# Five groups picked and five gathered, with the first ids spread by TensorE

**Profile.** One profiled execution on the slowest core, in us unless ns is written; L12 is line 12 of the kernel. 1 busy time (PEld: TensorE's weight loads), 2 busy tenths in 40 slices (PEclk: granted clock), 3 DMA queues, 4 the chain that ended last, 5 costly groups with the idle time before them and its releaser, 6 DMA issues.

```text
span 122.5 us, 3394 instructions; the slowest of 8 cores (119.1 to 124.2 us)
## 1 busy us (share of the span) xinstructions
PE 107.2 (87%) x1488; PEld 59.1 (48%) x1488; DVE 83.4 (68%) x95; ACT 53.1 (43%) x59; POOL 38.0 (31%) x36
## 2 busy tenths in 40 slices
PE   6939969989780499999999999999999999999691
PEld 4514434545340225465555555544555565458570
DVE  1069992899900836935978878896999999842201
ACT  2169898779990009989999211000000000011110
POOL 0620898334421444641633442533330000000000
PEclk9995999999999555799999999999999999999999
DMA  3999999999999999810000000000000000000000
GB/s 50 269 201 292 346 229 338 362 187 303 225 173 209 160 323 388 294 39 16 5 11 11 5 11 5 11 5 16 5 5 5 0 0 5 3 5 0 0 0 0
DMA packets 5846, 13.83 MB, mean 113 GB/s; under 512 B 1480, under 2 KB 2632, under 8 KB 5576
## 3 DMA queue, kind: packets, MB, share of 16 engines
q1 hardware_dynamic: 4368, 12.55, 37.6%
q0 software_dynamic: 1024, 0.53, 2.7%
q10 hardware_dynamic: 440, 0.55, 1.9%
HBM read 13.62 MB, written 0.00 MB: 111 GB/s over the span
## 4 chain that ended last, share of the span: by engine, by line
PE 76%; ACT 8%; issue 8%; DMA 5%; DVE 2%; SPq 0%; DVEq 0%; ACTq 0%
PE t_ps L430 27%; PE h_ps L479 21%; PE picked_ps L419 15%; DMA wide<-in_pick_ids 5%; ACT hot L285 5%; PE t_ps L434 5%; PE t_ps L553 3%; ACT hot L288 2%; PE t_ps L516 2%; PE t_ps L419 2%; DVE hid L403 1%; PE t_ps L531 1%; DVE ln_rstd L399 0%; DVE hid L405 0%; PE t_ps L524 0%
## 5 line engine op out<-in xcount | busy, mean ns | idle before, releaser
L361 DVE TENSOR_TENSOR u<-t_ps,x_cols 128x1024 f32<-128x1024 f32 x50 | 58.0, 1212 | 11.4 <-PE t_ps L430 5.8
L235 POOL DMA_INDIRECT x_rows<-in_table,index x32 | 37.8, 1183 | 52.0 <-DMA x_rows<-in_table,index 25.9
L430 PE MATMUL t_ps<-x_cols,w_sb 32*128 32x256 f32 x360 | 35.6, 419 | 6.1 <-issue 5.2
L430 PEld LDWEIGHTS t_ps<-x_cols,w_sb 32*128 32x128 f32 x360 | 21.8, 191 | 20.3 <-issue 15.7
L285 ACT ACTIVATE hot<-wide,early_sb 128x1024 f32<-128x1024 int32 x22 | 25.0, 1138 | 14.2 <-DMA wide<-in_pick_ids 13.0
L419 PE MATMUL picked_ps<-hot,tables_sb 128*32 128x256 f32 x368 | 25.2, 402 | 3.2 <-DVE hot L342 2.2
L479 PE MATMUL h_ps<-u,dw 128*16 128x256 f32 x400 | 27.9, 394 | 0.0
L342 DVE TENSOR_SCALAR hot<-wide,early_sb 128x1024 f32<-128x1024 int32 x32 | 21.9, 753 | 6.6 <-DMA wide<-in_pick_ids 6.6
L288 ACT ACTIVATE hot<-hot 128x1024 f32<-128x1024 f32 x22 | 23.3, 1059 | 0.7
L419 PEld LDWEIGHTS picked_ps<-hot,tables_sb 128*32 128x32 f32 x368 | 13.0, 115 | 14.4 <-issue 6.7
L479 PEld LDWEIGHTS h_ps<-u,dw 128*16 128x16 f32 x400 | 9.9, 98 | 14.9 <-issue 6.9
(11 more groups left out here) (35 smaller groups left out, 19.5 us busy)
## 6 DMA issues: line engine op xcount, KB each, us to landing
wide<-in_pick_ids SPq DMA_DIRECT2D x6, 512.0 KB, 7.4
tables_sb<-in_pick_tables SPq DMA_DIRECT2D x6, 320.0 KB, 27.6
dw<-in_dense_w SPq DMA_DIRECT2D x4, 304.0 KB
w_sb<-in_w_pairs SPq DMA_DIRECT2D x1, 1216.0 KB
tables_sb<-in_pick_tables SPq DMA_DIRECT2D x4, 256.0 KB, 10.9
w_sb<-in_w_pairs SPq DMA_DIRECT2D x1, 960.0 KB
w_sb<-in_w_pairs SPq DMA_DIRECT2D x1, 704.0 KB
consts_sb<-in_consts SPq DMA_DIRECT2D x1, 562.0 KB
```

The costliest lines, as they stand in the source:

```text
L235: pool.indirect_dma_start(x_rows[:, j, n, :], None, table, bass.IndirectOffsetOnAxis(ap=index[:, j, n:n + 1], axis=0),).then_inc(gathered[ ...
L361: nc.vector.tensor_tensor(u[:, n % U_RING], t_ps[:, bank:bank + 2], x.to_broadcast([128, 2, 2, PER_CORE]), ALU.mult).then_inc(u_ok, 1)
L430: return nc.tensor.matmul(t_ps[:, bank, k, :], w_sb[rows, at:at + ROW], x_cols[rows, a, :], start=True, stop=True)
```

**Timings so far.**

| | before |
|---|---|
| time, median of 3 runs (us) | 127.65 (127.33 to 128.59) |
| profiled execution's own time (us) | 126.63 |
| its span, slowest core (us) | 124.2 |
| spans of the eight cores (us) | 119.1 to 124.2 |
| PE busy | 107.2 us, 87% |
| DVE busy | 83.4 us, 68% |
| ACT busy | 53.1 us, 43% |
| POOL busy | 38.0 us, 31% |
| read from HBM | 13.62 MB |

**Computes.**

```python
e = jnp.stack([tbl_0[ids[:, 0]], ..., tbl_39[ids[:, 39]]], axis=1)   # 2048 x 40 x 32
xi, xj = x[:, idx_i, :], x[:, idx_j, :]                              # 780 pairs i < j
t = jnp.einsum('bpe,pef->bpf', xi, W)
p = jnp.einsum('bpf,bpf->bp', t, xj)
h = p @ dense_w + dense_b                                            # 780 -> 16
z = (h - mu) * rsqrt(var + 1e-3) * gamma + beta
h = relu(concat([z, dense_ctx]) @ W_top1 + b_top1)                   # 32 -> 512
h = relu(h @ W_top2 + b_top2)                                        # 512 -> 256
y = h @ W_top3
```

**Change tried.** One group less is picked and one more gathered, so 44 blocks are left and 40 gathers, and the gathered groups are 3, 5, 7, 8 and 9 instead of 4, 6, 8 and 9. The gathers from the thirteenth on are 1.25 multiplies apart instead of 1.7. The ids of the first three picked groups come as one load of 128 x 256; TensorE lays each row over all partitions by a product with a one-hot column, and ScalarE and VectorE copy the result into `wide`. Ids and tables of the fourth picked group are loaded ahead of the second part of W, those of the fifth ahead of the third.

```diff
-KINDS = "PPPPGPGPGG"
+KINDS = "PPPGPGPGGG"
-PICKED = (..., (38, 39, 4, 5), (7, 8, 9, 10), (13, 15, 16, 18))
+PICKED = (..., (38, 39, 4, 5), (7, 8, 9, 10))
-PICK_V = (8, 8, 8, 10, 10, 10)
+PICK_V = (8, 8, 8, 10, 10)
-MAKERS = ("VVAVVVAV", "VVAVAVVV", "VVAVVAVV",
-          "AVVVVVVAAV", "VVVAVAVVAV", "AAAAAAAAAA")
+MAKERS = ("VVVAVVAV", "VVAVAVVV", "VVVAAVVA",
+          "VVVVVAVVVV", "VAAAAAAAAA")
-PICKED_BY = [16, 27, 34, 37, 37, 44, 46, 49, 49, 51, 51, 54, ...]
-VECTOR_AT = [0 x19, 1 x6, 2, 2, 2, 4, 4, 4, 4]
+PICKED_BY = [16, 27, 31, 34, 38, 38, 41, 42, 44, ...]
+VECTOR_AT = [0 x18, 1 x5, 2, 2, 2, 3]
+SPREAD = 3
+SPREAD_AT = (0, 4, 10)
-PACE = 1.7
+PACE = 1.25
-WARM_START = 5
+WARM_START = 2

+def spread_bank(g, r):
+    return 2 * (g % 2) + r // 2
+def spread_row(g, r):
+    return 2 * (g // 2) + r % 2

 # SyncE
 sp.dma_start(index[:, :, :], ids).then_inc(index_in, 16)
-load_wide(sp, 0)
-load_wide(sp, 1)
+sp.dma_start(ids_raw[:, :], first_ids).then_inc(ids_in, 16)
 load_table(sp, 1)
-load_wide(sp, 2)
 load_table(sp, 2)
 load_w(0)
+for g in range(SPREAD, WIDE_RING):
+    load_wide(sp, g)
+    load_table(sp, g)
+load_w(1)
 load_dw(slice(0, DW_EARLY), dw_in)
-load_w(1)
-load_wide(sp, 3)
-load_table(sp, 3)
-load_w(2)
-for g in (4, 5):
+for g in range(WIDE_RING, PG):
     sp.wait_ge(hot_used, PICK_AT[g - WIDE_RING + 1])
     load_wide(sp, g)
     load_table(sp, g)
-    if g == 4:
-        load_w(3)
-        load_dw(slice(DW_EARLY, None), dw_late_in)
+    if g == WIDE_RING:
+        load_w(2)
+load_dw(slice(DW_EARLY, None), dw_late_in)
+load_w(3)

 # TensorE
+def spread_ids(g):
+    for r in range(SLOTS):
+        weights, rows = only_row(g, r)
+        part = nc.tensor.matmul(t_ps[:, spread_bank(g, r), r % 2, :], weights, rows, start=True, stop=True)
+        if r % 2:
+            part.then_inc(spread_mm, 1)
+pe.wait_ge(ids_ok, 1)
+pe.wait_ge(early_in, 16)
+spread_ids(0)
+spread_ids(1)
 for d in range(DUOS):
     for g, v in BLOCKS[PICKED_BY[d - 1] if d else 0:PICKED_BY[d]]:
+        if v == 4 and g + 2 < SPREAD:
+            pe.wait_ge(spread_act, act_spreads(g))
+            pe.wait_ge(spread_dve, g + 1)
+            spread_ids(g + 2)
         pick(g, v)
+    if d == 0:
+        pe.wait_ge(spread_act, act_spreads(SPREAD - 1))
+        pe.wait_ge(spread_dve, 2)

 # ScalarE
+def spread_out(g):
+    for half in range(1 if g < 2 else 2):
+        act.wait_ge(spread_mm, 2 * g + half + 1)
+        nc.scalar.activation(wide[:, g, 2 * half * PER_CORE:2 * (half + 1) * PER_CORE], spread_ps(g, half), ACT.Copy)\
+          .then_inc(spread_act, 1)

 # VectorE
+dve.wait_ge(ids_in, 16)
+nc.vector.tensor_copy(ids_row[:, :], ids_raw[:, :]).then_inc(ids_ok, 1)
+def spread_out(g):
+    dve.wait_ge(spread_mm, 2 * g + 2)
+    nc.vector.tensor_copy(wide[:, g, 2 * PER_CORE:], spread_ps(g, 1)).then_inc(spread_dve, 1)
```

More of the change, by code:

```diff
@@ L29 @@
 PICKED = ((2, 3, 12, 17), (19, 24, 32, 33), (34, 35, 36, 37),
-          (38, 39, 4, 5), (7, 8, 9, 10), (13, 15, 16, 18))
+          (38, 39, 4, 5), (7, 8, 9, 10))
 GATHERED = tuple(f for f in range(FIELDS) if not any(f in fields for fields in PICKED))
@@ L39 @@
 BLOCKS = [(g, v) for g in range(PG) for v in range(PICK_V[g])]
-MAKERS = ("VVAVVVAV", "VVAVAVVV", "VVAVVAVV",
-          "AVVVVVVAAV", "VVVAVAVVAV", "AAAAAAAAAA")
+MAKERS = ("VVVAVVAV", "VVAVVAVV", "VVVAAVVA",
+          "VVVVVAVVVV", "VAAAAAAAAA")
 TURNS = PER_CORE // 32
@@ L54 @@
 FIRST = [min(n for n, p in enumerate(PAIRS) if s in p[1:]) // 2 for s in range(GROUPS)]
-PICKED_BY = [16, 27, 34, 37, 37, 44, 46, 49, 49, 51, 51, 54, 54, 54, 54, 54, 54, 54, 54, 54, 54, 54, 54, 54, 54]
-VECTOR_AT = [0, 0, 0, 0, 0, 0, 0, 0, 0, 0, 0, 0, 0, 0, 0, 0, 0, 0, 0, 1, 1, 1, 1, 1, 1, 2, 2, 2, 4, 4, 4, 4]
+PICKED_BY = [16, 27, 31, 34, 38, 38, 41, 42, 44, 44, 44, 44, 44, 44, 44, 44, 44, 44, 44, 44, 44, 44, 44, 44, 44]
+VECTOR_AT = [0, 0, 0, 0, 0, 0, 0, 0, 0, 0, 0, 0, 0, 0, 0, 0, 0, 0, 1, 1, 1, 1, 1, 2, 2, 2, 3]
 DIAG = ((((0, 0), (0, 1), (0, 2), (1, 3)), ((3, 0), (2, 1), (2, 2), (2, 3))),
@@ L115, in hots_made, with tower @@
     return sum(maker(*b) == maker(g, v) for b in BLOCKS[:block_no(g, v) + 1])
-def tower(nc, ids, pick_ids, pick_tables, early, dense_ctx, table, w_pairs, dense_w, consts, w2, out):
+def tower(nc, ids, first_ids, pick_ids, pick_tables, early, dense_ctx, table, w_pairs, dense_w, consts, w2, out):
     ctx = ExitStack()
@@ L127, in tower @@
         index = sb("index", [128, GG, TURNS], I32)
-        early_sb = sb("early_sb", [128, GG + 4 * V_MAX])
+        early_sb = sb("early_sb", [128, GG + 4 * V_MAX + SLOTS])
+        ids_raw = sb("ids_raw", [128, PER_CORE], I32)
+        ids_row = sb("ids_row", [128, PER_CORE])
         x_rows = sb("x_rows", [128, GG, TURNS, EMB])
@@ L155, in tower, with only_row @@
         base = early_sb[:, 0:GG]
+        def only_row(g, r):
+            rows = slice(32 * spread_bank(g, r), 32 * spread_bank(g, r) + 32)
+            at = GG + 4 * V_MAX + spread_row(g, r)
+            return early_sb[rows, at:at + 1].to_broadcast([32, 128]), ids_row[rows, :]
         def row_of(g, v, sign):
@@ L185, in hid2_ps, with spread_ps @@
             return t_ps[:, M1 + m, 0, :]
-        index_in, early_in = sem("index_in"), sem("early_in")
+        def spread_ps(g, half):
+            bank = 2 * (g % 2) + half
+            return t_ps[:, bank, :, :].rearrange("p k n -> p (k n)")
+        index_in, early_in, ids_in = sem("index_in"), sem("early_in"), sem("ids_in")
+        ids_ok, spread_mm, spread_act, spread_dve = sem("ids_ok"), sem("spread_mm"), sem("spread_act"), sem("spread_dve")
         gathered = [sem(f"gathered{k}") for k in range(AHEAD)]
@@ L209, in group_ok, with wait_wide, act_spreads @@
             return (pick_ok, PICK_S.index(s) + 1) if KINDS[s] == "P" else (cols_ok, GATHER_S.index(s) + 1)
+        def wait_wide(engine, g):
+            if g < SPREAD:
+                engine.wait_ge(spread_act, act_spreads(g))
+                engine.wait_ge(spread_dve, min(g + 1, 2))
+            else:
+                engine.wait_ge(wide_in[g], 16)
+        def act_spreads(g):
+            return sum(1 if n < 2 else 2 for n in range(g + 1))
         def load_wide(queue, g):
@@ L279, in hots @@
                 n = block_no(g, v)
-                act.wait_ge(wide_in[g], 16)
+                wait_wide(act, g)
                 if n >= HOT_RING:
@@ L302, in _ @@
             act.wait_ge(early_in, 16)
-            copied = 0
+            def spread_out(g):
[3 more added lines that the diff above has]
+                      .then_inc(spread_act, 1)
+            copied = spread = 0
             for g, v in BLOCKS:
@@ L307, in _ @@
                     continue
+                while spread < SPREAD and block_no(g, v) >= SPREAD_AT[spread]:
+                    spread_out(spread)
+                    spread += 1
                 while copied < PG and block_no(g, v) >= PICK_AT[copied + 1] + 4:
@@ L338, in hots @@
                 n = block_no(g, v)
-                dve.wait_ge(wide_in[g], 16)
+                wait_wide(dve, g)
                 if n >= HOT_RING:
@@ L386, in _ @@
                   .then_inc(index_ok, 1)
+            def spread_out(g):
+                dve.wait_ge(spread_mm, 2 * g + 2)
+                nc.vector.tensor_copy(wide[:, g, 2 * PER_CORE:], spread_ps(g, 1)).then_inc(spread_dve, 1)
+            spread = 0
             for d in range(DUOS):
                 for at, b in zip(VECTOR_AT, [b for b in BLOCKS if maker(*b) == "V"]):
+                    while at == d and spread < 2 and block_no(*b) >= SPREAD_AT[spread]:
+                        spread_out(spread)
+                        spread += 1
                     if at == d:
@@ L619 @@
         "pick_tables": pick_tables,
-        "early": np.concatenate([base, rows[0], -rows[0], rows[1], -rows[1]], axis=1),
+        "early": np.concatenate([base, rows[0], -rows[0], rows[1], -rows[1],
+                                 np.tile(np.eye(32, SLOTS, dtype=np.float32), (4, 1))], axis=1),
         "table": all_rows,
@@ L634 @@
         dense = dense.reshape(2 * DENSE, QUARTERS, QUARTER).transpose(1, 0, 2).reshape(128, QUARTER)
+        first = np.zeros((128, PER_CORE), np.int32)
+        for g in range(SPREAD):
+            for r, f in enumerate(PICKED[g]):
+                first[32 * spread_bank(g, r) + spread_row(g, r)] = ids[:, f]
         in_maps.append({f"in_{k}": v for k, v in {
-            "ids": np.ascontiguousarray(rows_of), "pick_ids": np.ascontiguousarray(picked),
+            "ids": np.ascontiguousarray(rows_of), "first_ids": first, "pick_ids": np.ascontiguousarray(picked),
             "dense_ctx": np.ascontiguousarray(dense), **shared}.items()})
@@ L642 @@
     out = nc.dram_tensor("out", (QUARTERS, QUARTER), F32, kind="ExternalOutput").ap()
-    tower(nc, aps["ids"], aps["pick_ids"], aps["pick_tables"], aps["early"], aps["dense_ctx"], aps["table"], aps["w_pairs"],
```

(1 more changed line is left out.)

**Estimate beforehand.** Transfers were taken to bound the early part, VectorE the steady part. From duo 4 at 46 us, 64 us plus 4.7, 0.4 and 1, less 2.5, gave 67.5 and an end at 113.5; predicted time 117 us, range 112.5 to 121.5.

**After the run.** The edit cost 9.9% of the run time.

The change made the kernel slower: 140.51 us (median of 4 runs, 139.79 to 144.65) against 127.49 us, a ratio of 1.099 with a 95% interval of 1.088 to 1.110. Ratios and intervals leave out slow runs, here that of 144.65 us. The profiled execution took 139.79 us, its slowest core 138.0. It was predicted at 117.

The account below looks back on a forecast made before the run.

Parts of the forecast that it names:

- the first pair of multiplies (duo 0) at about 25.5 us: Start of the multiplies: stays near 25.5 us, as the eighth gather was expected issued near 21 us again.
- 88 us from there to the end: From duo 0 near 25.5 us to the end at 113.5; its last part, from duo 4 at 46 us, takes 67.5.
- the denser pace at 1 us: Late part of the kernel, up to its end: the last gather's wait adds 1 us.
- the eighth gather issued near 21 us: Ahead of the first multiply: issued at 21.88 us before, expected near 21 again, so duo 0 stays near 25.5 us.
- The comparisons were expected near 6 us: Start of the kernel: ids of three groups go through TensorE, comparisons start 3 us sooner; the gain doesn't reach the multiplies.
- The sixteenth gather: Ahead of duo 4: landed near 45 us, a new VectorE wait of some 3 us, duo 4 at 46 us.
- The strongest way to the other side: Gathers crawl among bulk loads, duo 0 at 32 us, duo 4 at 58, TensorE at half clock: about 129 us; slower: 0.03.

**Why the prediction was wrong.**

Predicted were 117 us with 112.5 to 121.5 around it; 140.5 were measured. The sum had two parts: the first pair of multiplies (duo 0) at about 25.5 us, and 88 us from there to the end (113.5 in all). On the slowest core both missed: duo 0 started at 39.05 us (+13.5), and the rest took 98.95 us (+11).

**Main cause: the late gathers, issued back to back, hold up cores 0 to 3.** The prediction priced the denser pace at 1 us, a last gather a little late. It didn't ask what runs of three and four gathers do to the engines beside them. In the kernel after, VectorE of cores 0 to 3 stands idle ahead of multiplies for up to 3.3 us at a time, 3.3 to 12.3 us in sum, with a releaser the profile can't name; on cores 0 and 3 the waits after 60 us each fall on a run of gathers and end 0.9 to 1.3 us after it. TensorE starves with it and is then at half clock for a stretch: 16 sum matmuls took 1.91 us instead of 1.06. From duo 0 to the end these cores took 94.5 to 100.5 us, cores 4 to 7 86.7 to 86.9. On core 2 these waits are 3.3 us of the 7.7 that it took longer than cores 4 to 7; the rest wasn't taken apart. With 24 of the 40 gathers left out and nothing else changed, the kernel took 128.6 us instead of 140.5 and all eight cores 85.4 to 86.5 from duo 0 on. With all 40 gathers kept but, from the seventeenth on, never more than two on their way, it took 133.2 us and the difference between the dies went from duo 0 on. So 7.3 of these 11.9 us come back by spacing the gathers alone. And the kernel before, with the pace set from 1.7 to 1.25 alone, got the same waits on cores 0 to 3 and became 2.5% slower. What passes between GpSimd and VectorE or TensorE in such a wait, and why on one die only, was not settled.

**The landing of the eighth gather had no term of its own.** This is the step that lost the gain on all other cores. The prediction had the eighth gather issued near 21 us, "again", and concluded that duo 0 stays near 25.5. That left 4.5 us for the rows to land and be transposed, and no row was read for it. In the kernel before, the eighth gather was issued at 21.88 us on the slowest core, and the eleventh, which waits for its rows, started at 29.06 after a wait for them: they had landed near 29 us, and nothing ahead of duo 0 needed them. After the change the transpose of these rows stands ahead of duo 0. With the gathers started early again, the eighth was issued at 19.8 to 22.8 us, as forecast, and its rows were transposed at 27.6 to 33.9; duo 0 followed at 28.0 to 34.3, 7.2 us later in the mean than before. That is more than half of the 12.9 us by which duo 0 slipped. Duo 0 doesn't use these rows; whether their transpose behind duo 0 would have brought it back was not run.

**The issue was late as well: 20.6 to 34.8 us.** The diff had the reason in plain sight: in VectorE's queue the conversion of the 128 KB of ids stands ahead of the sum that the gathers wait for, so the first gather moved from 3.3-3.9 to 6.0-7.3 us. With the two swapped, duo 0 started 5.8 us sooner in the mean, no core had a long gather (next paragraph), and the kernel took 135.2 us.

**A gather could grow from some 1.2 to over 6 us, and this was not in the sum at all.** On five of eight cores the fourth gather started at 15 to 17 us, inside a run of comparisons on VectorE, and ended 0.8 to 1.2 us after the first gap in that run (core 0: the run ends at 21.93, the gather at 23.13). On the three other cores it passed, in 1.1 to 1.3 us; on core 3 it did so inside a run of 14 comparisons like the others. The Trainium skill, SBUF — State Buffer, section "Who interferes with whom", says that GpSimd and a VectorE instruction in a mode of two ports exclude each other, with tensor_scalar among those that can enter one, and that a VectorE instruction outside these modes with at most one SBUF input doesn't contend. The trace agrees in direction: 6.31 us and 1.1 to 1.3 beside comparisons, 0.94 beside multiplies. That it is this lock was not tested by a run, and why a gather is held over some nine comparisons on five cores and over one or two on three others is open. By the same rule the waits on cores 0 to 3 would be something else: the multiplies read PSUM and one SBUF operand, and their mean is 1216 ns, 1212 before; it is the idle time ahead of them that grew.

**The wait for the eighth gather was thought to cost only itself.** It costs more, since it stands in VectorE's queue ahead of comparisons that TensorE needs. TensorE stood idle for 12.3 us on the slowest core, and its clock fell meanwhile to 0.50, where it was from 38 to 44 us.

**The comparisons were expected near 6 us, 3 us sooner; they began at 8.6 to 10.0 us, against 7.1 to 9.9 before.** On the slowest core the ids landed only at 6.65 us, and their conversion, TensorE's products and the copies took until 9.96. The way through TensorE gained nothing. The prediction hung no part of its time on this gain.

**What was right.** The loads shrank from 13.62 to 11.14 MB, and the steady part was worth what was forecast wherever the stalls didn't reach: 88 us were predicted from duo 0 to the end, cores 4 to 7 took 86.8, against 96.1 to 99.0 on the same cores before. This saving of about 11 us was eaten on these cores by a duo 0 that came 11 to 16 us later, so they ended within a few microseconds of before (123.4 to 127.9 against 120.0 to 124.2). The sixteenth gather, for which a new wait of 3 us ahead of duo 4 was forecast, made none: its transpose stood at 56.58 us on core 0, the rows had landed by then, and duo 4 came at 58.97, not at 46. With the table starts added first and 24 gathers left out, the kernel took 121.8 us, just above the predicted range though it did less work; duo 0 then still started at 29.5 to 34.3 us, not at 25.5. The strongest way to the other side that the prediction named, gathers that crawl, a late duo 0 and half clock behind the waits, at 129 us, did happen (duo 0 at 37.2 us in the mean, 32 in that case); the loss on cores 0 to 3 was missing from it.

**What to carry to other kernels.**

Before moving a gathered operand ahead of the first use, follow the chain to its first gather through every queue it passes: a wait put one line too high in VectorE's program cost 5 us here. Follow it to the landing too: take the time when the rows are there from whatever waits for them in the old trace, not from the row of the issue (21.88 us against 29 here). A wait in an in-order queue costs what all instructions behind it would have fed, so don't put the wait for the slowest data ahead of work that other engines need. And price the spacing of gathers as well as their number, on all eight cores: read the split between a common start and the end core by core, since a mean or a single core hides a loss that four of them have.

**What the runs showed of the hardware that was not expected.**

- Beside runs of three or more indirect DMAs (0.94 us each, mostly 0.30 apart) VectorE of cores 0 to 3 had waits of 0.2 to 3.4 us ahead of multiplies that the profile can't put down to anything, cores 4 to 7 never, in any of the kernels. Not each run brought one: after the change, on core 1, two multiplies began at 43.54 us beside the third of three gathers without a wait. With never more than two late gathers on their way it happened once, for 0.4 us.
- An indirect DMA's issue on GpSimd took 4.6 to 7.4 us in place of 0.95 when it fell into a long run of int32-to-float32 comparisons on VectorE, and ended at most 1.2 us after the first gap of the run. In two of the kernels the gap was a comparison that started 0.05 to 0.09 us late; the gathers, of 4.64 and 5.60 us, ended 0.87 us behind it. Not each did: in the kernel before, three gathers of 1.00 to 1.02 us stand inside a run of 18 comparisons (core 6), and one of 7.39 us in another (core 3). What decides between the two is open.
- With the gathers started early, between 14 and 34 us, beside loads of 207 to 283 GB/s, the rows of the eighth indirect DMA were transposed 7.2 to 11.6 us after its issue began, on seven cores as soon as they had landed. With the loads done, after 55 us, the landing came 2.2 to 4.1 us after the issue (cores 4 to 7 of the kernel after).
